# Attention's first keys, turn and queries between the pieces of the mixer's last scan, and the second sequence's ahead of the first scores

## The chip, the cores and the metric

The kernel runs on one core of one Trainium2 chip. The metric is device time in microseconds (us), from the first to the last work of the core. The engines are TensorE (PE, its weight loads PEld), VectorE (DVE), ScalarE (ACT), GpSimd (POOL) and SyncE (SP), which here only issues DMAs. Each engine runs its own instructions in order and waits on semaphores; a wait holds everything behind it on that engine.

## The reference

A decoder layer on x of shape (16, 256, 256) float32, with a second input ctx of the same shape:

```python
x = layernorm(x + mixer(x))            # conv of 4 taps, silu, a scan over the sequence, gate, W_out, + x
x = layernorm(x + xattn(x, ctx, ctx))  # 16 heads of 16; softmax(q k^T / 4) v, W_o
x = layernorm(x + ffn(x))              # top-1 of 8 experts, 640 slots each, relu

# in the mixer:
def step(h, u):
    h = h @ A.T + u * Bv
    return (h, h @ Cv)
_, s = jax.lax.scan(step, h0, jnp.swapaxes(x_ssm, 0, 1))
ssm_out = s[..., None] * xh + Dv * xh
y = (ssm_out * silu(gate)) @ W_out.T + b_out
```

The scan gives one number s for each sequence and position. Everything up to the experts is independent from sequence to sequence, so one sequence of 256 positions is the unit of work in attention.

## The kernel before

Three stages follow each other in the program: `mixer_in`, `attend` and `experts`.

`mixer_in` works on eight groups of two sequences: projections (L222), convolution on DVE, silu on ACT, gating on POOL. `inject` (L226) turns a group's xh into the scan's input u. The scan is done with matmuls for all 16 sequences at once after the last group: `w_end` gives the state at the end of each block of 16 positions into ps_gate (L315), four copies on DVE bring it to `ends` (L514), `w_loc` gives what a block adds itself (L322), `w_lag` what earlier blocks add (L326), DVE copies s_all (L523), TensorE transposes it (L332), DVE copies s_rows (L525) and signals `st_ready`, and SP stores it in four DMAs to scan_dram (L182). The first two sequences' scan was done earlier in the same way in ps_set (first_ends, first_scan), so that sequence 0's mixer_out (`first_out`, L277) and the first layer norm (r1, x1; L499 to L519) run here already, and sb, the scan row of sequences 0 and 1, is loaded from scan0_dram.

`attend` runs a software pipeline over steps n. Step n does, for sequence n: keys (`keys`, L824, in two halves m, the first of them at the end of the step before), the turn of x1 (a transpose through the identity, L852) and queries (L859), all of them through one PSUM bank, ps_d; for sequence n-1: scores for the row maxima (L881, eight pairs of heads, each followed by a maximum on DVE, L1301, for which the next pair waits) and values (L833); for sequence n+1: y on DVE (L1319), `mixer_out` (L844, two pieces t), r1, its statistics and x1 on DVE (L1333 to L1345) with POOL's power (L800) and POOL's x2b (L751, L753); for older sequences the transposed scores, exponentials, weighted values, output projection and router. The order on TensorE is written out by hand by h = 0 to 15 within a step.

Keys and queries do not go to the scores from ps_d. ACT adds the bias (L1056, `kq`), ACT rounds it to the high half (L1065), POOL makes the low half (L757), SP stores both halves to halves_dram (`store`, L678, two DMAs each) and loads them in another layout into kst and qst (`keys_in`, L659, `queries_in`, L671, four DMAs for each half `lo` of the heads). A `lo` half's scores wait for those loads. SP also issues load_s (sb, L648), load_x (xres, L635) and load_ctx (L642); ctx of sequence n+2 is loaded when keys and values of sequence n are done with the buffer. `half` is one buffer, so ACT's next rounding waits for the store before it.

At the head of `attend` the engines wait for the end of the mixer, and the value bias times W_o (L816, signals `setup_pe`) runs first:

```python
        pe.wait_ge(c["st_ready"], 2)
        pe.wait_ge(s["rstd1"], 1)
        for k in range(KD):
            mm = pe.matmul(ps_e[:, 0:D], c["bv_rep"][:, k, :], w["o"][:, k, :], start=(k == 0), stop=(k == KD - 1))
        mm.then_inc(s["setup_pe"], 1)
```

and the turn of step 0 waits at L977 to L980 for the set-up, among it `ones_in`, two DMAs from SP into kst (L685). SP's load functions wait for `setup_pe` (`settled`), too.

Of the kernel before, what the change touches and what calls it, by code (L numbers as in the profile page):

```python
# [71 lines left out]
def mixer_in(nc, block, T, PS, sem, c, dram):  # L72
# [33 lines left out]
    ps_gate = PS("ps_gate", [P, 2, 512], F32)  # L106
    ps_u = PS("ps_u", [P, 512], F32)
    ps_set = PS("ps_set", [P, 512], F32)
# [28 lines left out]
    def _(sp):  # L137
# [42 lines left out]
        sp.wait_ge(st_ready, 2)  # L180
        for cq in range(4):
            sp.dma_start(dram["scan"].rearrange("b (q c i) -> q b c i", q=4, c=4)[cq],  # L182
                         c["s_rows"][B * cq:B * (cq + 1), :].rearrange("p (c n) -> p c n", c=4)[:, :, 0:L]
                         ).then_inc(c["scan_out"], 16)
# [25 lines left out]
    def _(pe):  # L210
# [101 lines left out]
        pe.wait_ge(u_ready, NG)  # L312
        pe.wait_ge(gate_ready, MH * NG)
        for q in range(Q4):
            mm = pe.matmul(ps_gate[:, 0, 0:NC * B], w_end[:, q].rearrange("p r n -> p (r n)"),  # L315
                           u[:, q].rearrange("p c b -> p (c b)"), start=(q == 0), stop=(q == Q4 - 1))
        mm.then_inc(end_mm, 1)

        uc = u[:].rearrange("p q (cq c4) b -> p q c4 cq b", c4=4)
        for c4 in range(4):  # L320
            for q in range(Q4):
                pe.matmul(ps_xh[NS * c4:NS * (c4 + 1), 0, 0:4 * B], w_loc[:, q, :], uc[:, q, c4],  # L322
                          start=(q == 0), stop=False, skip_group_check=True)
        pe.wait_ge(ends_ready, 2)
        for lag in range(4):
            mm = pe.matmul(ps_xh[:, 0, lag * B:4 * B], w_lag[:, lag].rearrange("p c n -> p (c n)"),  # L326
                           ends[:, 0:4 - lag, :].rearrange("p c b -> p (c b)"),
                           start=False, stop=(lag == 3), skip_group_check=True)
        mm.then_inc(s_mm, 1)

        pe.wait_ge(s_ready, 2)
        pe.transpose(ps_gate[0:4 * B, 0, 0:P], s_all[:].rearrange("p c b -> p (c b)"), c["eye"][:]  # L332
                     ).then_inc(st_mm, 1)
# [59 lines left out]
    def _(dve):  # L393
# [117 lines left out]
        dve.wait_ge(end_mm, 2)  # L511
        for c4 in range(4):
            rows = slice(NS * c4, NS * (c4 + 1))
            last = nc.vector.tensor_copy(ends[rows], ps_gate[rows, 0, 0:NC * B].rearrange(  # L514
                "p (cq c4 b) -> p c4 cq b", c4=4, b=B)[:, c4])
        last.then_inc(ends_ready, 1)
# [5 lines left out]
        dve.wait_ge(s_mm, 2)  # L522
        nc.vector.tensor_copy(s_all[:], ps_xh[:, 0, 0:4 * B].rearrange("p (c b) -> p c b", b=B)).then_inc(s_ready, 1)  # L523
        dve.wait_ge(st_mm, 2)
        nc.vector.tensor_copy(c["s_rows"][:], ps_gate[0:4 * B, 0, 0:P]).then_inc(st_ready, 1)  # L525
        dve.wait_ge(st_ready, 2)
# [3 lines left out]
def attend(nc, block, T, PS, sem, c, dram):  # L530
# [64 lines left out]
    def run(eng, step, end=B + 4):  # L595

        for n in range(-1, FIRST):
# [33 lines left out]
    def _(sp):  # L631
# [49 lines left out]
        sp.wait_ge(c["st_mm"], 2)  # L681
        sp.wait_ge(c["scaled"], 5)
        sp.wait_ge(s["rstd1"], 1)
# [3 lines left out]
        sp.wait_ge(c["scan_out"], 128)  # L687

        def step(n, p):
            first = isinstance(n, int) and n < 0  # L690
            if on(n, -2) and not first:
                load_s(n + 2, p)
# [11 lines left out]
            if on(n, 0):  # L704
# [35 lines left out]
    def _(pool):  # L740
        pool.wait_ge(c["st_mm"], 2)
        pool.wait_ge(c["st_ready"], 2)
# [15 lines left out]

        def rstd2(j):
# [3 lines left out]
        def step(n, p):  # L763
            q = 1 - p
            if on(n, 0):
                split_lo(n, s["k_hi"], s["k_split"])
            if on(n, 4):
# [27 lines left out]
            if on(n, -1):  # L795
                if isinstance(n, int) and n == -1:
                    pool.wait_ge(s["vo_row"], 1)
                else:
                    pool.wait_ge(s["var1_ready"], n + 2)
                    nc.gpsimd.tensor_tensor(ve1[:], ve1[:], power[:], ALU.pow).then_inc(s["rstd1"], 1)  # L800
                pool.wait_ge(s["x1_done"], n + 2)
                nc.gpsimd.tensor_tensor(gated[:, 0:KT, bass.ds((n + 1) * S, S)], x1[:],
                                        c["b_o"][:, None, :].to_broadcast([P, KT, D]), ALU.add
                                        ).then_inc(s["x1_kept"], 1)
# [6 lines left out]
    def _(pe):  # L811
        pe.wait_ge(c["loaded"], 16 * len(c["loads"]))
        pe.wait_ge(c["st_ready"], 2)
        pe.wait_ge(s["rstd1"], 1)
        for k in range(KD):
            mm = pe.matmul(ps_e[:, 0:D], c["bv_rep"][:, k, :], w["o"][:, k, :], start=(k == 0), stop=(k == KD - 1))  # L816
        mm.then_inc(s["setup_pe"], 1)

        def keys(j, p, m):
            if m == 0:  # L820
# [1009 lines left out]
```

## Time and profile before

| what | us |
|---|---|
| median of 3 runs | 891.89 |
| lowest and highest | 891.1, 897.04 |
| the profiled execution, whole | 892.89 |
| its span on the core, first to last instruction | 891.1 |
| TensorE matmuls busy in the span | 799.7 (90%) |
| VectorE busy | 594.9 (67%) |
| ScalarE busy | 403.1 (45%) |
| mean granted TensorE clock | 0.948 of full |

How to read it: the shares are means over stages that differ. The granted clock has two levels, 0.5 (1.2 GHz) and 1.0 (2.4 GHz); a value between them is a stretch that held both. The change touches some 50 us, from the end of the mixer at about 133 to the second step of scores at about 182.

### The profile page before, as it was taken

The page shows a single profiled execution, that of the slowest core. Times are in us where ns is not written, and L with a number is a line of the kernel's source. Part 1 is how long each engine was busy: PE and PEld are TensorE (multiplying, and loading weights), DVE is VectorE, ACT ScalarE, POOL GpSimd, SP SyncE. Part 2 cuts the span into 40 slices and gives each one's busy share as a digit, 9 for nine tenths or more (in the row PEclk, how much of TensorE's full clock was granted, in tenths as well). Part 3 has the DMA queues.
Part 4 walks back from the last instruction along what each step waited for, and adds up shares of the span by engine and source line. Part 5 has one row for each costly group of instructions (what it writes and reads, how often), then busy time and mean ns, then how long its engine had stood idle before and what let it go on. Part 6 is the DMA issues. An engine that isn't in the chain of part 4 may idle for free. (4 is left out here: it accounts for less than half of the span.)

```text
span 891.1 us, 16520 instructions
## 1 busy us (share of the span) xinstructions
PE 799.7 (90%) x5722; PEld 628.8 (71%) x5722; DVE 594.9 (67%) x1452; ACT 403.1 (45%) x644; POOL 351.6 (39%) x288
## 2 busy tenths in 40 slices
PE   8998987788998999999999998875799999999993
PEld 6776765556666666666766665544699999999993
DVE  5889873556877777777787777644266666666653
ACT  5665642145554555555655546551244234423420
POOL 1332353333344444545445533224321454245423
PEclk9999997889999999999999999886699999999997
DMA  4112912544354644545545534130512433243100
GB/s 132 48 47 60 296 54 70 157 144 139 118 163 124 173 120 128 157 125 158 159 118 134 153 101 143 60 112 27 177 48 90 126 118 105 90 134 123 50 19 31
DMA packets 76081, 100.93 MB, mean 113 GB/s; under 512 B 11065, under 2 KB 63522, under 8 KB 76024
## 3 DMA queue, kind: packets, MB, share of 16 engines
q1 hardware_dynamic: 72568, 92.06, 34.7%
q0 software_dynamic: 3456, 8.13, 2.5%
q8 instruction: 33, 0.54, 0.3%
q14 instruction: 24, 0.20, 0.1%
HBM read 65.47 MB, written 35.74 MB: 114 GB/s over the span
## 5 line engine op out<-in xcount | busy, mean ns | idle before, releaser
L1301 DVE TENSOR_REDUCE nmax<-ps_m 128x4 f32<-128x1024 f32 x128 | 156.6, 1224 | 50.5 <-PE ps_m L881 38.4
L1099 ACT ACTIVATE pt<-ps_a 128x1024 f32<-128x1024 f32 x128 | 131.4, 1027 | 99.6 <-PE ps_a L891 75.8
L1574 ACT ACTIVATE hid<-ps_h 128x640 fp32r<-128x640 f32 x64 | 45.1, 705 | 147.0 <-PE ps_h L1502 147.0
L1502 PE MATMUL ps_h<-xt,w_hi 128*128 128x320 f32 x512 | 101.4, 321 | 1.0 <-DVE xt L1589 1.0
L881 PE MATMUL ps_m<-kst,qst 48*128 48x256 f32 x512 | 66.1, 337 | 28.1 <-DVE nmax L1301 24.3
L1624 DVE SCALAR_TENSOR_TENSOR hid<-ps_h,hid 128x640 fp32r<-128x640 f32 x64 | 52.8, 825 | 49.2 <-ACT hid L1574 48.7
L1674 POOL DMA_INDIRECT out_rows<-gated,token x40 | 49.9, 1247 | 88.6 <-issue 88.6
L881 PEld LDWEIGHTS ps_m<-kst,qst 48*128 48x128 f32 x512 | 39.6, 190 | 63.5 <-DVE nmax L1301 33.8
L1502 PEld LDWEIGHTS ps_h<-xt,w_hi 128*128 128x128 f32 x512 | 80.6, 193 | 4.2 <-DVE hid L1624 2.4
L757 POOL TENSOR_TENSOR half<-kq,half 128x512 fp32r<-128x512 f32 x32 | 41.5, 1296 | 100.9 <-ACT half L1065 100.9
L1516 PE MATMUL ps_y<-w,hid 128*128 128x512 f32 x320 | 80.1, 392 | 0.0
L194 POOL TENSOR_TENSOR gated<-xh,sgate 128x512 f32<-128x512 f32 x32 | 41.9, 1310 | 86.8 <-ACT xh L350 86.7
L453 DVE SCALAR_TENSOR_TENSOR conv<-ps_xh,taps,conv 128x510 f32<-128x510 f32 (+2 forms) x96 | 71.7, 747 | 3.4
L906 PE MATMUL ps_o<-pt,vals 128*32 128x256 f32 x1024 | 72.0, 401 | 0.0
L1516 PEld LDWEIGHTS ps_y<-w,hid 128*128 128x128 f32 x320 | 57.7, 189 | 10.3
L789 POOL DMA_INDIRECT rows_dram<-pay,dest x32 | 35.1, 1095 | 64.7 <-DVE dest L1267 56.0
L844 PE MATMUL ps_d<-w_out_sb,y 128*128 128x256 f32 x240 | 59.4, 393 | 1.4 <-ACT kq L1056 1.0
L1502 PE MATMUL ps_h<-xt,w_lo 128*128 128x320 f32 x256 | 59.2, 313 | 0.0
L891 PE MATMUL ps_a<-qst,kst 49*128 49x256 f32 x512 | 53.6, 287 | 2.2 <-ACT pt L1099 2.0
L844 PEld LDWEIGHTS ps_d<-w_out_sb,y 128*128 128x128 f32 x240 | 45.0, 197 | 8.3 <-issue 2.8
L1662 POOL TENSOR_TENSOR w<-gated,w 128x2048 fp32r<-128x2048 f32 x8 | 38.9, 4864 | 27.0 <-ACT w L1560 26.8
L1522 PEld LDWEIGHTS ps_y<-w,hid 128*128 128x128 f32 x320 | 43.0, 190 | 4.4 <-DVE hid L1624 1.9
(206 smaller groups left out, 1602.7 us busy)
## 6 DMA issues: line engine op xcount, KB each, us to landing
halves_dram<-half SPq DMA_DIRECT2D x64, 256.0 KB, 2.5
gated<-in_w SPq DMA_DIRECT2D x16, 1024.0 KB, 5.1
kst<-halves_dram SPq DMA_DIRECT2D x64, 128.0 KB, 2.7
qst<-halves_dram SPq DMA_DIRECT2D x64, 128.0 KB, 3.0
rows_dram<-blank SPq DMA_DIRECT2D x1, 5160.0 KB, 22.3
gated<-rows_dram SPq DMA_DIRECT2D x7, 645.0 KB, 4.3
x_raw<-in_x_t SPq DMA_DIRECT2D x8, 512.0 KB, 3.9
xres<-in_x SPq DMA_DIRECT2D x16, 256.0 KB, 3.4
```

The source lines that it names most:

```text
L453: op = nc.vector.scalar_tensor_tensor(out[:, :, late:S], ps[:, :, 0:S - late], taps[:, m, k:k + 1], out[:, :, late:S], ALU.mult, ALU.add)
L844: mm = pe.matmul(ps_d[:, t * D:(t + 1) * D], y[:, m, t * P:(t + 1) * P], w["out"][:, m, :], start=(m == 0), stop=(m == MH - 1), skip_group ...
L881: mm = pe.matmul(ps_m[:, side, t, :], qst[base:base + MR, p, k, t * P:(t + 1) * P], kst[base:base + MR, p, k, :], start=True, stop=True, s ...
L891: mm = pe.matmul(ps_a[:, side, t, :], kst[base:base + MR + 1, p, k, t * P:(t + 1) * P], qst[base:base + MR + 1, p, k, :], start=True, stop ...
L906: mm = pe.matmul(ps_o[VW * i:VW * (i + 1), g, :], vals[:, p, t, h, :], pt[:, h // 2 % 4, h % 2, t, :], start=(t == 0), stop=(t == KT - 1), ...
L1099: nc.scalar.activation(pt[:, k % 4].rearrange("p s t q -> p (s t q)"), ps_a[:].rearrange("p s t q -> p (s t q)"), ACT.Exp).then_inc(s["exp ...
L1301: nc.vector.tensor_reduce(nmax[:, q, :, :, h // 2].rearrange("p t s -> p s t"), ps_m[:], AX.X, ALU.max, negate=True).then_inc(s["max_done" ...
L1502: mm = pe.matmul(ps_h[:, f % 2, c2, 0:HC], w1[a][:, p, k, f * P:(f + 1) * P], xt[:, b, p, k, c2 * HC:(c2 + 1) * HC], start=(n == 0 and k = ...
L1516: pe.matmul(ps_y[:, (p + t) % 2, 0:2 * D], hid[:, HI, f, t * P:(t + 1) * P], w2[:, p, f].rearrange("p a d -> p (a d)"), start=(f == 0), st ...
L1574: nc.scalar.activation(hid[:, HI, f, :].rearrange("p (c n) -> p c n", c=2), ps_h[:, f % 2, :, 0:HC], ACT.Relu).then_inc(s["hid_hi"], 1)
L1624: nc.vector.scalar_tensor_tensor(hid[:, LO, f, :].rearrange("p (c n) -> p c n", c=2), ps_h[:, f % 2, :, 0:HC], 0.0, hid[:, HI, f, :].rearr ...
L1674: nc.gpsimd.indirect_dma_start(out=dram["out"], out_offset=bass.IndirectOffsetOnAxis(ap=token[:, p, t:t + 1], axis=0), in_=new[:, p, t, :] ...
```

## The change

In `mixer_in` the pieces of the last scan become functions that `attend` calls, on TensorE, DVE and SP. ps_set and ps_u exchange their banks, so that ps_d lies on ps_set, which is free once r1 is made.

On TensorE the new `first_step` takes the place of steps -1 and 0. It puts sequence 0's keys, turn and queries between the scan's pieces, then mixer_out and the first half of the keys of sequence 1. Step 1 begins with the second half of these keys, the turn and the queries of sequence 1, and no longer has them between its scores:

```diff
+        def first_step():
+            keys(0, 0, 0)
+            keys(0, 0, 1)
+            c["late_ends"](pe)
+            c["late_local"](pe)
+            for k in range(KD):
+                mm = pe.matmul(ps_e[:, 0:D], c["bv_rep"][:, k, :], w["o"][:, k, :], start=(k == 0), stop=(k == KD - 1))
+            mm.then_inc(s["setup_pe"], 1)
+            pe.wait_ge(s["k_out"], 1)
+            pe.wait_ge(s["x1_done"], 1)
+            turn(ps_d, x1, s["x1t_mm"])
+            c["late_lags"](pe)
+            pe.wait_ge(c["scaled"], 5)
+            queries(0, 0)
+            queries(0, 1)
+            c["late_turn"](pe)
+            mixer_out(1, 0)
+            mixer_out(1, 1)
+            keys(1, 1, 0)
+
         def step(n, p):
             q = 1 - p
+            second = isinstance(n, int) and n == 1
+            if second:
+                keys(1, 1, 1)
+                pe.wait_ge(s["setup_dve"], 2)
+                pe.wait_ge(s["vo_row"], 1)
+                pe.wait_ge(s["ones_in"], 32)
+                pe.wait_ge(c["st_ready"], 2)
+                pe.wait_ge(s["k_out"], 2)
+                pe.wait_ge(s["x1_done"], 2)
+                turn(ps_d, x1, s["x1t_mm"])
+                queries(1, 0)
+                queries(1, 1)
...
-                if h == 1 and on(n, 0):
+                if h == 1 and on(n, 0) and not second:
                     keys(n, p, 1)
...
-                if h == 3 and on(n, 0):
+                if h == 3 and on(n, 0) and not second:
...
-                if h == 6 and on(n, 0):
+                if h == 6 and on(n, 0) and not second:
...
-        run(pe, step, B + 1)
+        first_step()
+        run(pe, step, B + 1, 1)
```

On DVE the copies of the scan's ends move behind x1 of sequence 0, and y of sequence 1 stands between the scan's copies instead of in step 0:

```diff
-        dve.wait_ge(c["scaled"], 5)
-        dve.wait_ge(s["rstd1"], 1)
+        c["late_ends_out"](dve)
+        dve.wait_ge(s_in[1], 16)
+        for m in range(MH):
+            op = nc.vector.scalar_tensor_tensor(y[:, m, :], sb[:, 1], c["d_col"][:, m:m + 1], gated[:, m, S:2 * S],
+                                                ALU.add, ALU.mult)
+        op.then_inc(s["y_done"], 1)
+        c["late_states"](dve)
         dve.wait_ge(s["setup_pe"], 1)
         nc.vector.tensor_tensor(c["b_o"][:], c["b_o"][:], ps_e[:, 0:D], ALU.add).then_inc(s["vo_row"], 1)
+        c["late_rows"](dve)
```

On SP the scan's four stores leave the head of the queue for a place between sequence 0's query store and its keys_in, and the wait for them, with load_s of sequence 2, comes behind queries_in of sequence 0:

```diff
-        sp.wait_ge(c["st_mm"], 2)
         sp.wait_ge(c["scaled"], 5)
-        sp.wait_ge(s["rstd1"], 1)
+        sp.wait_ge(s["x1_done"], 1)
+        sp.wait_ge(s["k_mm"], 1)
...
-        sp.wait_ge(c["scan_out"], 128)
-
         def step(n, p):
...
                 store(n, p, 1, s["q_split"], q_st)
+                if start:
+                    c["late_store"](sp)
                 keys_in(n, p, 0)
...
                 queries_in(n, p, 0)
+            if start:
+                sp.wait_ge(c["scan_out"], 128)
+                load_s(2, 0)
```

On POOL the sum that keeps x1 of sequence 0 (L802) moves behind the low half of its keys, and the waits for `st_mm` and `st_ready` at the head go. ACT loses the waits for `st_mm`, `st_ready` and `rstd1` at its head; its order stays.

## Rows read from the trace of the kernel before

**Rows 1.** Busy time, settled stretch: length, five engines, clock, DMA share, GB/s.

```profile
256.00:283.00 27.00, 24.36 (x211) 17.69 (x210) 21.23 (x57) 14.66 (x26) 13.17 (x12) 1.00 0.47 142
```

**Rows 2.** TensorE's timeline, hand-over: start, length, operation, count, [idle before, releaser].

```profile
133.47 1.08 PE L232 MATMUL ps_u<-xh,w_ssm 128*32 128x128 f32 x32
135.04 1.99 PE L315 MATMUL ps_gate<-u,w_end 128*128 128x256 f32 x8 [0.49 <-ACT u L355]
136.97 1.39 PE L322 MATMUL ps_xh<-u,w_loc 128*32 128x64 f32 x32
138.29 1.06 PE L326 MATMUL ps_xh<-ends,w_lag 128*128 128x64 f32 x8
...
141.33 1.89 PE L824 MATMUL ps_d<-ctx,w_k_sb 128*128 128x256 f32 x8
145.34 0.63 PE L852 MATMUL ps_d<-eye,x 128*128 128x128 f32 x4 [2.12 <-DMA kst<-ones_r]
146.65 3.78 PE L859 MATMUL ps_d<-x1t,w_q_sb 128*128 128x256 f32 x8 [0.68 <-ACT x1t L1118]
151.45 6.04 PE L844 MATMUL ps_d<-w_out_sb,y 128*128 128x256 f32 x16 [1.02 <-ACT kq L1056]
158.37 1.10 PE L824 MATMUL ps_d<-ctx,w_k_sb 128*128 128x256 f32 x4 [0.88 <-DVE r L1333]
160.68 0.50 PE L881 MATMUL ps_m<-kst,qst 48*128 48x256 f32 x4 [1.21 <-DMA qst<-halves_dram]
```

**Rows 3.** The same timeline, through the first step of scores.

```profile
162.50 0.50 PE L881 MATMUL ps_m<-kst,qst 48*128 48x256 f32 x4 [0.26 <-DVE nmax L1301]
...
164.33 0.80 PE L881 MATMUL ps_m<-kst,qst 48*128 48x256 f32 x4
166.45 0.80 PE L881 MATMUL ps_m<-kst,qst 48*128 48x256 f32 x4 [1.32 <-DVE nmax L1301]
...
171.41 2.00 PE L833 MATMUL ps_d<-w_v_sb,ctx 128*128 128x256 f32 x8 [0.50 <-ACT kq L1056]
...
174.13 1.97 PE L844 MATMUL ps_d<-w_out_sb,y 128*128 128x256 f32 x8 [0.29 <-issue]
...
178.38 0.50 PE L881 MATMUL ps_m<-kst,qst 48*128 48x256 f32 x4
...
181.79 0.50 PE L881 MATMUL ps_m<-kst,qst 48*128 48x256 f32 x4 [1.31 <-DVE nmax L1301]
```

**Rows 4.** Busy time in slices of 2 us, columns as in rows 1.

```profile
148.00:150.00 2.00, 2.00 (x6) 1.35 (x4) 0.00 (x0) 0.00 (x0) 0.00 (x0) 0.50 0.33 114
...
160.00:162.00 2.00, 1.32 (x8) 0.97 (x8) 1.51 (x3) 0.00 (x0) 1.15 (x2) 1.00 0.79 236
162.00:164.00 2.00, 1.57 (x10) 1.01 (x8) 1.40 (x2) 1.46 (x3) 0.63 (x2) 0.76 0.85 213
```

**Rows 5.** Timelines of ACT, of DVE and of POOL, same stretch.

```profile
150.47 0.84 ACT L1056 ACTIVATE kq<-ps_d,bq 128x256 f32<-128x256 f32 x2 [3.87 <-PE ps_d L859]
...
157.53 0.69 DVE L1333 TENSOR_TENSOR r<-ps_d,x2b 128x512 f32<-128x512 f32 x1 [12.48 <-PE ps_d L844]
...
160.40 0.73 DVE L1345 TENSOR_SCALAR x<-r,mv,ve 128x256 f32<-128x256 f32 x2 [0.83 <-POOL ve L800]
...
168.43 1.67 DVE L1319 SCALAR_TENSOR_TENSOR y<-sb,d_col_sb,gated 128x256 f32<-128x256 f32 x4
...
152.03 1.26 POOL L757 TENSOR_TENSOR half<-kq,half 128x512 fp32r<-128x512 f32 x1 [5.85 <-ACT half L1065]
...
154.60 1.26 POOL L753 TENSOR_TENSOR x2b<-x2b,xres 128x512 f32<-128x512 f32 x1
```

**Rows 6.** Timeline of SP's DMA issues.

```profile
140.32 1.75 SPq L182 DMA_DIRECT2D scan_dram<-s_rows  x4
...
156.23 1.75 SPq L671 DMA_DIRECT2D qst<-halves_dram  x4
```

**Rows 7.** DMAs on halves_dram from 140 to 185, both directions: us to landing.

```profile
DMA to landing us min/median/max: 2.2/3.0/5.3
```

More of the change, by code:

```diff
@@ L178, in _, with late_store @@
             sp.dma_start(c["sb"][:, p], dram["scan0"][p:p + 1, :].to_broadcast([P, S])).then_inc(s["s_in" + str(p)], 16)
[L180 to L184, printed above, removed]
+        def late_store(sp):
+            sp.wait_ge(st_ready, 2)
+            for cq in range(4):
+                sp.dma_start(dram["scan"].rearrange("b (q c i) -> q b c i", q=4, c=4)[cq],
+                             c["s_rows"][B * cq:B * (cq + 1), :].rearrange("p (c n) -> p c n", c=4)[:, :, 0:L]
+                             ).then_inc(c["scan_out"], 16)
+        c["late_store"] = late_store
     @block.gpsimd
@@ L324, in _, with late_ends @@
[L324 to L333, printed above, removed]
+        def late_ends(pe):
+            pe.wait_ge(u_ready, NG)
+            pe.wait_ge(gate_ready, MH * NG)
+            for q in range(Q4):
+                mm = pe.matmul(ps_gate[:, 0, 0:NC * B], w_end[:, q].rearrange("p r n -> p (r n)"),
+                               u[:, q].rearrange("p c b -> p (c b)"), start=(q == 0), stop=(q == Q4 - 1))
+            mm.then_inc(end_mm, 1)
@@ new lines, in late_local, with late_lags @@
+        def late_local(pe):
+            uc = u[:].rearrange("p q (cq c4) b -> p q c4 cq b", c4=4)
+            for c4 in range(4):
+                for q in range(Q4):
+                    pe.matmul(ps_xh[NS * c4:NS * (c4 + 1), 0, 0:4 * B], w_loc[:, q, :], uc[:, q, c4],
+                              start=(q == 0), stop=False, skip_group_check=True)
+        def late_lags(pe):
+            pe.wait_ge(ends_ready, 2)
+            for lag in range(4):
+                mm = pe.matmul(ps_xh[:, 0, lag * B:4 * B], w_lag[:, lag].rearrange("p c n -> p (c n)"),
+                               ends[:, 0:4 - lag, :].rearrange("p c b -> p (c b)"),
+                               start=False, stop=(lag == 3), skip_group_check=True)
+            mm.then_inc(s_mm, 1)
@@ L510, in _ @@
         nc.vector.tensor_scalar(c["ve1"][:], c["mv1"][:, :, 1], EPS, None, ALU.add).then_inc(s["var1_ready"], 1)
[L511 to L516, printed above, removed]
         dve.wait_ge(s["rstd1"], 1)
@@ L593, in attend, with run @@
     FIRST, LAST = 6, B - 3
-    def run(eng, step, end=B + 4):
-        for n in range(-1, FIRST):
+    def run(eng, step, end=B + 4, start=-1):
+        for n in range(start, FIRST):
             step(n, n % 2)
@@ L686, in _ @@
                          c["ones_r"][:].bitcast(F32)).then_inc(s["ones_in"], 16)
-        sp.wait_ge(c["scan_out"], 128)
         def step(n, p):
             first = isinstance(n, int) and n < 0
-            if on(n, -2) and not first:
+            start = isinstance(n, int) and n == 0
+            if on(n, -2) and not first and not start:
                 load_s(n + 2, p)
@@ L766, in step @@
                 split_lo(n, s["k_hi"], s["k_split"])
+            if isinstance(n, int) and n == 0:
+                pool.wait_ge(s["vo_row"], 1)
+                keep_x1(0)
             if on(n, 4):
@@ L794, in step @@
                 residual(n + 1, q)
[L795 to L804, printed above, removed]
+            if on(n, -1) and not (isinstance(n, int) and n == -1):
+                pool.wait_ge(s["var1_ready"], n + 2)
+                nc.gpsimd.tensor_tensor(ve1[:], ve1[:], power[:], ALU.pow).then_inc(s["rstd1"], 1)
+                keep_x1(n + 1)
             if on(n, 3) and not late:
@@ L1314, in step @@
                     picked(n - 4)
-                if h == 7 and on(n, -1) and not first:
+                if h == 7 and on(n, -1) and not first and not (isinstance(n, int) and n == 0):
                     dve.wait_ge(s_in[q], use(n + 1, 16, q))
```

56 lines of the change are left out of this document (25 added, 31 removed).

## The prediction, made before the change was run

> **What bounds it now.** I read three views. First, the busy time by stage: a settled stretch of attention [rows 1] has TensorE busy 24.4 of 27 us at the full granted clock. Nothing in the change touches that stretch, so it can only shift it. Second, the timeline of TensorE where the mixer hands over to attention [rows 2]. Read the starts against the ends: from 133.47 to 181.79 [rows 2, 3] TensorE runs pieces of 1 to 6 us with waits between. The scan's last pieces follow one another, then sequence 0's keys, turn and queries, then mixer_out of sequence 1, and the first scores come only at 160.68. What ends the wait there is the transfer of sequence 0's queries [rows 2]. Third, the clock in slices of 2 us [rows 4]: in 148 to 150 it is 0.50, that is 1.2 of 2.4 GHz, and in 162 to 164 it falls to 0.76, on the way to half. It fell there after matmuls had filled 1.3 of 2 us with no gap above 1.21 us [rows 2, 4]. So this stretch is a serial chain through all engines, and what ends it is the second step of scores, at 181.79 [rows 3]. I take every gain or loss from the start of that row. From there on the programs are the same, each wait in them is on work that shifts along, and the sum is made against the profile's span of 891.1.
>
> **Sequence 0, moved forward.** TensorE is free at 133.47 + 1.08 = 134.55 [rows 2]. Keys of sequence 0 need r1, which the last mixer_out already released before, and a context loaded long since, so they start at once. The new order, all durations from [rows 2] at full clock: keys 1.89, ends 1.99, local 1.39, bias product 1.10 (four matmuls, as the row at 158.37), turn 0.63, lags 1.06, queries 2.00 (eight matmuls of that shape in the values row [rows 3]; the 3.78 at 146.65 is the same work at half clock [rows 2, 4]). The sum is 10.06, so queries end at 144.61. It is the full clock because TensorE has no gap in it: the key bias on ACT (0.84 [rows 5]) is over at 137.4, over three microseconds before the turn needs its bank; the copies of ends and states on DVE pass under the local and the query matmuls. Before, they ended at 150.43: 5.8 earlier. About 1.8 of that is clock, 2.1 is the wait for ones_r at the turn [rows 2], the rest is the scan's small waits, now filled. The scan's last transpose follows at 144.9.
>
> **SP's queue.** The scan's four stores (1.75 of issue [rows 6]) leave the head of the queue and stand now between the query store and keys_in. Before, from the query bias at 150.47 [rows 5] to the start of queries_in at 156.23 [rows 6] took 5.76, and from there to the first scores at 160.68 another 4.45. Now the bias starts at 144.61 + 0.12 = 144.73, and with 1.75 more the queries are in SBUF at 144.73 + 5.76 + 1.75 + 4.45 = 156.7. Behind these stores on SP wait keys_in, queries_in, the wait for scan_out and load_s(2); only the first two are on a path. The key store waits for load_x(1), which waits for the bias product at about 141; it lands by 144.5 by the median of 3.0 [rows 7], before ACT overwrites that tile at 145.6.
>
> **Sequence 1, put ahead of the scores.** This is the new path. Query bias ends at 145.57, mixer_out(1) starts at 145.71 (0.14 later, as 151.45 follows 151.31 [rows 2, 5]). TensorE was dense until then, so I take full clock: 2 x 1.97 = 3.94 [rows 3] instead of 6.04 [rows 2], end 149.65. DVE's r1 also needs POOL's x2b, whose three operations end 155.86 - 150.47 = 5.39 after the start of the query bias [rows 5], so at 150.12; r1 starts at 150.2. Keys start 0.84 after it (157.53 to 158.37 [rows 2, 5]), at 151.04, take 1.89 and their bias 0.96: 153.9. x1 is done 3.60 after r1 (157.53 to 161.13 [rows 5]), at 153.8. Turn 0.63, copy 0.68 (145.97 to 146.65 [rows 2]), queries 2.00 at full clock: first scores at 157.2. At half clock, the turn at most doubled (1.2) and queries 3.78: 159.6. Both are behind the transfer's 156.7, so the 1.75 on SP costs nothing; without this cover it would cost up to 1.75.
>
> **The first step of scores.** From first scores to 181.79 took 21.1 before [rows 2, 3]. It loses keys(1,1), the turn and the queries of sequence 1, and its first four scores then stand alone. At full clock a pair follows the last after 1.83 (162.50 to 164.33), at half after 2.12 (164.33 to 166.45) [rows 3]; DVE's maximum is the bound either way, so taking matmuls from between them saves nothing there. Full clock: 4 x 1.83 = 7.3 to the fifth; then DVE's y (1.67 [rows 5]) and a maximum give 3.0 to the sixth, with the values (2.00 [rows 3]) underneath; the last two with mixer_out take 2.7 and 2.4, and from the eighth to the next step 181.79 - 178.38 = 3.4 [rows 3]. Sum 18.8. With the clock at half from the second or third scores until the values have run: 2 x 1.83 + 2 x 2.12 = 7.9, then 0.8 + 3.8 = 4.6 with the values on the path, then 2.7, 2.4, 3.4. Sum 21.0.
>
> **Which clock.** In the new order TensorE between 149.65 and 155.3 has keys 1.89 and a turn, 2.5 of 5.7 us, and between the first four scores 0.5 of each 1.83. Both are thinner than what stood before the fall at 162 to 164 [rows 4]. By that nearest row I take half clock for sequence 1's queries, and again from the middle of the lone scores: 159.6 + 21.0 = 180.6, 1.2 us before 181.79. Ends: 157.2 + 18.8 = 176.0 (gain 5.8), and the loss below. The Trainium skill says otherwise: "TensorE: Matmul & The Clock Gate", section "Why this matters for your kernels", has the clock drop after a long idle gap between bursts of matmuls. No gap of the new start is long in that sense, so by that page the clock would hold and the gain be 5.8; the trace here does not agree, since the fall at 162 to 164 came with no gap above 1.21 us [rows 2, 4].
>
> **Other edits, at nothing.** ACT's, POOL's and DVE's dropped waits at their heads stand behind later ones; ones_r goes out earlier on SP; the kept x1 on POOL (1.3) runs while POOL waits for the query half; the memset on DVE moves behind the rows' copy, while DVE waits for mixer_out(1). The exchange of two banks in PSUM moves no work.
>
> **Rivals.**
> A, the clock holds at 2.4 GHz through keys(1) and the lone scores. For it: full clock right up to 160 to 162 [rows 4] at two thirds busy. Against: the new stretch is thinner. Gain 5.8, time 886.1.
> B, slower: the clock falls before sequence 1's keys. It decides if the fall comes before 151.0. Keys 3.78 instead of 1.89, turn and queries at half: scores at 161.4. Then four pairs at 2.12 (8.5), 4.6, a mixer_out piece also at half (2.7 + 1.1 = 3.8), 2.4, 3.4 = 22.7: 184.1, 2.3 later, 894.2; if mixer_out(1) too takes its old 6.04, 2.1 more, 896.3. For it: thin work from 149.65. Against: 15 us of dense work just before.
> C, hidden anyway: load_ctx(2) waits for the values of sequence 0, and queries_in(1) stands behind it on SP. Values end at 159.6 + 7.9 + 4.6 = 172.1, so queries_in starts near 172.6 and lands at 177.1, 3.5 before it is wanted. It needs a landing 3.5 longer; the longest here is 5.3 against a median of 3.0 [rows 7]. Then the step starts where it did: 891.9.
>
> **Numbers.** The span of 891.1 and the median of 891.89 are 0.8 apart; the gain goes on the median: 891.89 - 1.2 = 890.7. Chances: forecast (gain 0 to 3) 0.5, A 0.22, B 0.17, C 0.07, something unforeseen 0.04. The forecast alone is 889 to 892. The range takes in A (886.1, less the 0.8 by which two runs of one kernel differ) and most of B: 885.3 to 895.5. A measurement of this kernel tells about 1%, 8.9 us, from no change. None of A, B, C reaches that; beyond them are the losses of B carried into the next steps and a settled step that changes its length, so faster 0.03, within 0.92, slower 0.05.
>
> **What would show it.** Right: queries of sequence 0 ending near 144.6 in 2.0 us; first scores near 159.6 released by TensorE's own queries, not by a transfer; a granted clock of half in the new start and values of about 3.8 us; the second step of scores near 180.6, and steps after it as long as before. Wrong: second queries of 2.0 us and a step near 176 (A); keys(1) of 3.8 us (B); the second step released by a query transfer (C); or settled steps of another length, which no row here speaks of.

## The result, and the profile after

Over ten runs of each the changed kernel takes 887.49 us (884.97 to 890.62) and the kernel before 895.37 (891.1 to 897.04). The ratio is 0.9924, interval 0.9902 to 0.9946: 6.8 us faster, with 4.8 and 8.8 as the bounds. The profiled execution took 887.59, with a span of 885.8. (The medians themselves are 7.9 apart.) It is a real gain and under 1%. The size of the gain is not the forecast's: 1.2 us was forecast, less than a fifth of it.

The page of after, its span, busy times and clock:

```profile
span 885.8 us, 16515 instructions
...
PE 794.2 (90%) x5722; PEld 626.0 (71%) x5722; DVE 594.1 (67%) x1452; ACT 402.9 (45%) x644; POOL 351.7 (40%) x288
...
PEclk9999998789999999999999999885799999999997
```

The busy time is the old one but for TensorE's 799.7, which is now 794.2. The number of matmuls is the same, and the mean granted clock is 0.951 instead of 0.948.

TensorE's timeline of after through the hand-over, in the columns of [rows 2]:

```profile
126.56 5.31 PE L280 MATMUL ps<-w_out_sb,y 128*128 128x256 f32 x16 [3.63 <-DVE y L502]
...
132.81 1.99 PE L841 MATMUL ps_d<-ctx,w_k_sb 128*128 128x256 f32 x8
...
140.12 1.97 PE L876 MATMUL ps_d<-x1t,w_q_sb 128*128 128x256 f32 x8
...
143.10 3.69 PE L861 MATMUL ps_d<-w_out_sb,y 128*128 128x256 f32 x16 [0.91 <-ACT kq L1098]
148.94 2.40 PE L841 MATMUL ps_d<-ctx,w_k_sb 128*128 128x256 f32 x8 [2.14 <-DVE r L1381]
152.47 1.08 PE L869 MATMUL ps_d<-eye,x 128*128 128x128 f32 x4 [1.13 <-ACT kq L1098]
154.23 3.42 PE L876 MATMUL ps_d<-x1t,w_q_sb 128*128 128x256 f32 x8 [0.68 <-ACT x1t L1160]
157.57 0.50 PE L898 MATMUL ps_m<-kst,qst 48*128 48x256 f32 x4
...
166.28 3.78 PE L850 MATMUL ps_d<-w_v_sb,ctx 128*128 128x256 f32 x8
...
178.46 0.50 PE L898 MATMUL ps_m<-kst,qst 48*128 48x256 f32 x4 [1.37 <-DVE nmax L1349]
```

The second step of scores starts at 178.46 instead of 181.79 [rows 3], 3.3 earlier. Of these, 1.6 are older than the hand-over: mixer_out of sequence 1's mixer (L280) starts at 126.56, before at 128.16. So the hand-over itself gains 1.7. The other 2 us of the two spans' 5.3, and more in other runs, must lie behind 178.46, where the programs are the same. One row shows it. The turn of the maxima (ps_e from nmax) runs twice in each of the sixteen steps that have it. Its group in before, before again (a run below) and after: operation, count, shortest, median and longest in ns, start of the first and of the last:

```profile
L869 PE MATMUL ps_e<-eye,nmax x32: 269/270/353, 182.2 to 577.9; 128*16 128x128 f32 x32
```

```profile
L869 PE MATMUL ps_e<-eye,nmax x32: 269/270/278, 185.4 to 581.6; 128*16 128x128 f32 x32
```

```profile
L886 PE MATMUL ps_e<-eye,nmax x32: 269/270/278, 178.9 to 571.6; 128*16 128x128 f32 x32
```

From the first to the last: 395.7 and 396.2 before, 392.7 after. The settled steps got 3 us shorter; what follows them to the end of the span takes 313.2 us before and 314.2 after, which gives 1 back. Two steps stand out. (Steps 6 to 13 are the loop, two steps to a pass; the others are written out.) From turn to turn, step 7 of before takes 28.1 us (28.3 in the second trace) and step 14 takes 28.5 (28.5); after has 26.9 and 26.6 there. The granted clock of before falls in both, and that of after does not fall at all between 192 and 556. Windows of before: stretch, length, five engines, clock, DMA share, GB/s:

```profile
313.00:317.00 4.00, 3.94 (x22) 1.89 (x22) 3.02 (x9) 0.89 (x2) 1.48 (x2) 0.57 0.03 6
511.00:515.00 4.00, 4.00 (x21) 3.01 (x20) 2.76 (x9) 1.72 (x4) 1.29 (x2) 0.57 0.39 131
```

What stands ahead of such a fall is a late VectorE. Its timeline in step 14 of before, then TensorE's, with start, length, operation and [idle before, releaser]:

```profile
506.43 0.74 DVE L1194 BATCH_NORM_STATS2 st<-pay 128x6 f32<-128x256 f32 x2
507.28 0.18 DVE L1201 BATCH_NORM_AGGREGATE mv<-st 128x2 f32<-128x6 f32 x1
507.69 0.18 DVE L1201 BATCH_NORM_AGGREGATE mv<-st 128x2 f32<-128x6 f32 x1 [0.23 <-issue]
507.91 0.99 DVE L1221 TENSOR_SCALAR ve<-mv 128x2 f32<-128x2 f32 x1
508.81 1.21 DVE L1301 TENSOR_REDUCE nmax<-ps_m 128x4 f32<-128x1024 f32 x1
```

```profile
510.08 0.50 PE L881 MATMUL ps_m<-kst,qst 48*128 48x256 f32 x4 [0.79 <-DVE nmax L1301]
...
510.75 3.38 PE L859 MATMUL ps_d<-x1t,w_q_sb 128*128 128x256 f32 x8
```

The same operations in after:

```profile
501.54 0.74 DVE L1242 BATCH_NORM_STATS2 st<-pay 128x6 f32<-128x256 f32 x2
502.39 0.25 DVE L1249 BATCH_NORM_AGGREGATE mv<-st 128x2 f32<-128x6 f32 x2
502.67 0.17 DVE L1269 TENSOR_SCALAR ve<-mv 128x2 f32<-128x2 f32 x1
502.75 1.22 DVE L1349 TENSOR_REDUCE nmax<-ps_m 128x4 f32<-128x1024 f32 x1
```

```profile
504.34 0.50 PE L898 MATMUL ps_m<-kst,qst 48*128 48x256 f32 x4
...
505.01 1.99 PE L876 MATMUL ps_d<-x1t,w_q_sb 128*128 128x256 f32 x8
```

Between the two operations that aggregate the statistics (bn_aggr) VectorE of before waits 0.23 us for nothing that the profile shows ("issue"), and a tensor_scalar on two numbers takes 0.99 instead of 0.17. From the stats to the maximum it needs 2.38 instead of 1.21. The scores wait 0.79 for that maximum, where in after they do not wait, and the queries behind them take 3.38 at half clock instead of 1.99. The long step 7 has the same shape: at the end of step 6, 3 us ahead of it, VectorE pauses between stats and aggregate in before, and not in after:

```profile
308.86 0.76 DVE L1194 BATCH_NORM_STATS2 st<-r 128x6 f32<-128x256 f32 x2
310.07 0.25 DVE L1201 BATCH_NORM_AGGREGATE mv<-st 128x2 f32<-128x6 f32 x2 [0.46 <-DVE st L1194]
```

```profile
305.74 0.75 DVE L1242 BATCH_NORM_STATS2 st<-r 128x6 f32<-128x256 f32 x2
306.60 0.25 DVE L1249 BATCH_NORM_AGGREGATE mv<-st 128x2 f32<-128x6 f32 x2
```

These pauses stand at the same instructions in both traces of before: in the first half of the loop's body, and in the first step behind the loop. The one in the loop comes back in its later passes, at half the length, and a third one stands in step 5, ahead of the loop; after has none of them:

```profile
266.56 0.17 DVE L1238 FIND_INDEX8 where<-top,lg 128x8 uint32<-128x8 f32 x1 [0.21 <-issue]
...
365.30 0.25 DVE L1201 BATCH_NORM_AGGREGATE mv<-st 128x2 f32<-128x6 f32 x2 [0.23 <-DVE st L1194]
```

None of the work around them was touched. What the change did to VectorE there is to move it: ahead of the loop the new program has three instructions fewer, all of them waits (1989 in the whole trace instead of 1992), so every later instruction of VectorE stands three places earlier in its code.

### The profile page after: what moved, and what is told of

Its sections match the earlier page's. It is cut to its first block and busy times, and to the rows that moved or that the text cites. A ratio compares the mean times of both kernels' runs of the same rounds, so it can differ in the third digit from the quotient of the medians.

```text
span 885.8 us, 16515 instructions
## 1 busy us (share of the span) xinstructions
PE 794.2 (90%) x5722; PEld 626.0 (71%) x5722; DVE 594.1 (67%) x1452; ACT 402.9 (45%) x644; POOL 351.7 (40%) x288
## 5 line engine op out<-in xcount | busy, mean ns | idle before, releaser
L861 PE MATMUL ps_d<-w_out_sb,y 128*128 128x256 f32 x240 | 57.0, 381 | 1.0 <-ACT kq L1098 0.9
L1710 POOL TENSOR_TENSOR w<-gated,w 128x2048 fp32r<-128x2048 f32 x8 | 38.9, 4864 | 26.9 <-ACT w L1608 26.8
```

The source lines that it names most:

```text
L861: mm = pe.matmul(ps_d[:, t * D:(t + 1) * D], y[:, m, t * P:(t + 1) * P], w["out"][:, m, :], start=(m == 0), stop=(m == MH - 1), skip_group ...
```

## The experiments

Eleven more runs were made, in three sets: both kernels once more and nine variants. Kernels of a set share the runs of the kernel before. Ratios are to before, with their intervals. "Hand-over" is from the start of the last mixer_out of the mixer (L277 before, L280 after) to the first turn of the maxima; "settled" is from the first to the last start of that turn, as in the row above.

| kernel | median, us | ratio to before | mixer_out starts | hand-over | settled |
|---|---|---|---|---|---|
| before | 895.4 | | 128.2 | 54.1 | 395.7 |
| before again | 897.5 (one) | | 128.1 | 57.3 | 396.2 |
| bank_only | 895.5 | 1.001 [0.9992, 1.0028] | 127.7 | 55.4 | 396.3 |
| seq1_only | 894.7 | 0.999 [0.9971, 1.001] | 128.2 | 56.4 | 397.0 |
| before_dve_m3 | 891.7 | 0.9964 [0.9948, 0.9981] | 128.2 | 54.0 | 389.6 |
| after_dve3 | 891.8 | 0.9975 [0.9957, 0.9992] | 127.7 | 53.1 | 395.5 |
| after | 887.5 | 0.9924 [0.9902, 0.9946] | 126.6 | 52.3 | 392.7 |
| after again | 887.8 | 0.9909 [0.9882, 0.9937] | 126.2 | 55.2 | 393.1 |
| seq0_only | 888.2 | 0.9925 [0.9902, 0.9948] | 126.6 | 53.2 | 390.0 |
| filled | 887.5 | 0.9919 [0.9893, 0.9946] | 127.8 | 52.7 | 390.0 |
| stores_last | 888.5 | 0.9926 [0.9904, 0.9947] | 128.8 | 53.3 | 389.9 |
| resid_first | 887.8 | 0.9921 [0.9902, 0.9941] | 129.4 | 51.5 | 391.8 |
| warm_resid | 887.1 | 0.9912 [0.9886, 0.9938] | 126.5 | 52.2 | 391.7 |

**Both kernels again.** The first question was what of the difference comes back.

> The kernel before once more, unchanged, for a second trace. Theory L: its hand-over takes 55 to 59 us in a typical execution, with more of it at half the clock than in the first trace, and its mixer and its settled steps take within 1.5 us of what the new kernel's take. Theory S: the hand-over takes 53 to 54 us again and the steps from the first maxima transpose to the last 395 to 398, 3 us or more above the new kernel's.

> The changed kernel once more, unchanged, for a second trace and the same chip as the next three. The first trace puts the hand-over (start of the last first_out matmuls to the second step of scores) at 51.9 us against 53.6 before, a gain of 1.7, while the medians lie some 7 us apart. Theory L (luck of one trace): the hand-over gains more in most executions than in the two first traces, because the trace of before was of its fastest run; then this trace again shows about 52 us, at most 1.5 off, and settled steps as long as before. Theory S (settled steps): the gain outside the hand-over belongs to the new kernel; then its 16 steps, from the first maxima transpose to the last, again take about 392.6 us where before took 395.6.

The settled part came back on both sides (396.2, 393.1), and so did VectorE's pauses in before and their absence in after. The hand-over didn't: 57.3 and 55.2, 3 us longer than in the first traces of either, so one trace of it is worth no more than that. In the second trace of after, sequence 1's keys took 3.65 instead of 2.40, at half clock, and the first scores came 32.4 after mixer_out's start instead of 31.0.

**Sequence 0 alone.** The scan in pieces with sequence 0's keys, turn and queries between them, and sequence 1's left where they were:

```diff
             if second:
-                keys(1, 1, 1)
                 pe.wait_ge(s["setup_dve"], 2)
...
-                turn(ps_d, x1, s["x1t_mm"])
-                queries(1, 0)
-                queries(1, 1)
...
-                if h == 6 and on(n, 0) and not second:
+                if h == 6 and on(n, 0):
```

> Only the first half of the change: sequence 0's keys, turn and queries between the scan's pieces, and mixer_out and the first half of the keys of sequence 1 after them; the second half of these keys, the turn and the queries of sequence 1 stay between the first scores, as before. Theory F (the forward move of sequence 0 brings the gain; the hoist of sequence 1 only swaps a wait for a serial chain): the first scores start when sequence 0's queries land, about 156 in the changed kernel's time instead of 157.6, and the step of scores takes about 21 as before, so the second step starts at 177 to 178.5 and the time is the changed kernel's within 2 us. Rival H (the hoist brings it): the second step starts near 181, the time is 2.5 us or more above the changed kernel's.

888.2: as fast as the whole change. The first scores come earlier (28.2 after mixer_out's start instead of 31.0) and the first step takes that back (to the turn 25.0 instead of 21.3), so moving sequence 1's queries ahead of the scores is no gain and no loss that these runs can tell.

**Sequence 1 alone.** The other part by itself, in the kernel before, with VectorE's program as it was:

```diff
+            second = isinstance(n, int) and n == 1
+            if second:
+                keys(1, 1, 1)
+                pe.wait_ge(s["k_out"], 2)
+                pe.wait_ge(s["x1_done"], 2)
+                turn(ps_d, x1, s["x1t_mm"])
+                queries(1, 0)
+                queries(1, 1)
...
-                if h == 6 and on(n, 0):
+                if h == 6 and on(n, 0) and not second:
```

> The kernel before with one part of the change alone: the second half of the keys, the turn and the queries of sequence 1 stand ahead of the first scores; the scan stays in one piece, VectorE's instructions keep their places. Theory D: the hand-over may gain or lose up to 2 us (the 3.8 us of queries leave the first step of scores, which goes from 21 to 18 or 19 us, and stand in front of it, k0 +32.5 becomes 34 to 36), the settled part stays 395.6 to 396.1, so 894 to 897. Rival C: the settled part falls to 393 as in the changed kernel, 892 or less.

No change, and a settled part of 397.0. The first scores came 34.4 after mixer_out's start, 1.9 later than before, and the step from there to the turn was 22.0.

**The clock kept up.** Matmuls without use in the changed kernel's gaps: four behind the scan's last pieces, and some ahead of sequence 1's keys, its queries and its scores:

```diff
+        def filler(count):
+            for _ in range(count):
+                pe.matmul(ps_a[:, 0, 0, :], eye[:], w["o"][:, 0, :], start=True, stop=True, skip_group_check=True)
```

> The changed kernel with extra matmuls, whose result nobody reads, in the waits of the new start: four while TensorE waits for r1 of sequence 1, two before its turn, one before its queries, and two after each of the first four pairs of scores. Theory C (the clock is the price, rival A of the prediction is what holding it would give): the granted clock stays at 1.0 from 134 to 176, keys of sequence 1 take 1.9, its queries 2.0, the values 2.0; first scores at about 156, the second step of scores at 174 to 175.5, and the time is 3 to 4 us below the changed kernel's. Rival N: the extra matmuls cost what the clock gives, or the maxima on VectorE bound the step anyway; the time is within 1 us of the changed kernel's or above.

It did most of what rival A asks for: the granted clock is 1.00 from 131 to 168, past the first five scores. After and filled, windows as above:

```profile
150.00:158.00 8.00, 6.20 (x21) 4.03 (x19) 0.86 (x3) 2.36 (x5) 3.21 (x3) 0.57 0.57 179
```

```profile
150.00:158.00 8.00, 7.42 (x36) 5.29 (x37) 2.93 (x8) 2.89 (x6) 3.21 (x3) 1.00 0.67 200
...
168.00:176.00 8.00, 6.83 (x22) 5.00 (x23) 3.56 (x3) 0.00 (x0) 0.00 (x0) 0.57 0.54 146
```

The first scores came 28.3 after mixer_out's start, and the way from there to the turn grew to 24.4. What stopped it is VectorE's y. It took 4.75 us beside three operations of POOL, the maximum behind it came late, TensorE waited for that, and then the clock fell at 168. VectorE's y and TensorE's sixth scores in filled:

```profile
163.23 4.75 DVE L1376 SCALAR_TENSOR_TENSOR y<-sb,d_col_sb,gated 128x256 f32<-128x256 f32 x4
```

```profile
169.17 0.80 PE L898 MATMUL ps_m<-kst,qst 48*128 48x256 f32 x4 [3.28 <-DVE nmax L1358]
```

Of the 5.8 us that I gave rival A nothing can be measured: 887.5. No run kept POOL away from y and held the clock at once.

**VectorE's place.** The test of the pauses: the kernel before with five waits taken out that an earlier wait of VectorE, or its own order, already covers, which moves its later instructions three places ahead, to where the changed kernel has them; and the changed kernel with six waits more on what is long there, which moves them three places back:

```diff
-        dve.wait_ge(st_ready, 2)
...
-        dve.wait_ge(c["scaled"], 5)
-        dve.wait_ge(s["rstd1"], 1)
...
         dve.wait_ge(s["setup_dve"], 2)
-        dve.wait_ge(c["scaled"], 5)
-        dve.wait_ge(s["vo_row"], 1)
```

```diff
-        dve.wait_ge(c["loaded"], 16 * len(c["loads"]))
+        for _ in range(7):
+            dve.wait_ge(c["loaded"], 16 * len(c["loads"]))
```

> The kernel before, with four redundant waits of VectorE taken out ahead of the loop over the sequences, so that every later instruction of VectorE stands three places earlier, where it stands in the changed kernel; all work, its order and the other engines stay. Theory D (the settled steps are shorter in the changed kernel because VectorE's pauses, 0.46 us ahead of a bn_aggr in step 7 and 0.23 + 0.8 us in step 14, come from the place of its instructions in its code and are gone from there): steps 28.3 and 28.5 become 26.6 to 27, the clock does not fall there, first to last of the sixteen turns of the maxima 392.6 to 393.0 instead of 395.6 to 396.1, and the time is about 3 us under the kernel before (892). Rival C (the changed hand-over itself makes the later steps shorter, by when the engines enter them): 395.6 to 396.1 and the time of before (895.4). Rival P (the place of TensorE's instructions, which the change shifts too): as C.

> The changed kernel with six redundant waits of VectorE put at the start of the attention, so that every later instruction of VectorE stands three places later, where it stands in the kernel before. Theory D: the pauses come back in steps 7 and 14 (steps of 28.0 and 28.5), the clock falls there for 3.4 us each, settled part 395.6 to 396.1 instead of 392.6 to 393.0, and the time is 3 us over the changed kernel (891). Rivals C and P: no change, settled part 392.6 to 393.0 and 887.5 to 888.

(The first of these expectations counts four: the wait on `scaled` stood twice. Two waits can share one instruction; the traces have 1989 and 1992 instructions of VectorE.) Both went as the theory of the place says. The kernel before lost 3.2 us (1.7 to 4.7) and its settled part fell to 389.6. The changed kernel went from 887.5 and 887.8 to 891.8 and its settled part rose to 395.5. The turn's groups, the kernel before moved ahead, and the changed kernel moved back:

```profile
L868 PE MATMUL ps_e<-eye,nmax x32: 269/270/278, 182.2 to 571.8; 128*16 128x128 f32 x32
```

```profile
L886 PE MATMUL ps_e<-eye,nmax x32: 269/270/277, 180.8 to 576.3; 128*16 128x128 f32 x32
```

In the changed kernel moved back, the pauses are there again, at the same instructions and with the same lengths to 0.01 us:

```profile
308.92 0.25 DVE L1250 BATCH_NORM_AGGREGATE mv<-st 128x2 f32<-128x6 f32 x2 [0.46 <-DVE st L1243]
...
505.33 0.18 DVE L1250 BATCH_NORM_AGGREGATE mv<-st 128x2 f32<-128x6 f32 x1 [0.23 <-issue]
505.55 1.00 DVE L1270 TENSOR_SCALAR ve<-mv 128x2 f32<-128x2 f32 x1
```

One part of the expectation failed. I had put the cost on the clock's two falls in steps 7 and 14. In this trace (and in that of seq1_only) the pauses are there and the clock holds in both steps, yet the settled part is as long: steps 5, 6 and 14 take 27.3, 27.3 and 27.4 instead of 26.5, 26.9 and 26.6 in the kernel before moved ahead, and the last one 26.6 instead of 23.6. In step 5 the pause of 0.21 brings the last quarter of VectorE's y beside a POOL operation: y takes 2.68 to 2.70 there in all five traces with before's place, and 1.67 in the eight others. In the last step the clock fell for longer, from 553 on:

```profile
553.00:568.00 15.00, 12.75 (x83) 8.75 (x82) 8.21 (x29) 5.74 (x11) 3.12 (x3) 0.54 0.24 72
```

```profile
553.00:568.00 15.00, 12.04 (x115) 7.91 (x113) 9.63 (x31) 6.95 (x12) 4.21 (x4) 0.89 0.20 62
```

(the changed kernel moved back, and the kernel before moved ahead). So the place decides the length of the settled part, in five traces with before's place (395.5 to 397.0) against eight with the new one (389.6 to 393.1); in which step the clock then takes its share differs from trace to trace.

**The bank exchange.** In all four traces of kernels with the old banks the granted clock was 0.50 at 10 to 12 us and the last mixer_out of the mixer began at 128.1 or 128.2; in the six with the new ones the view had 1.00 there.

```diff
     ps_gate = PS("ps_gate", [P, 2, 512], F32)
+    ps_set = PS("ps_set", [P, 512], F32)
     ps_u = PS("ps_u", [P, 512], F32)
-    ps_set = PS("ps_set", [P, 512], F32)
```

> The kernel before with the change's exchange of two PSUM banks (ps_u and ps_set) alone. The mixer of sequence 0 and 1 ends at 128.1 to 128.2 in the four traces of kernels without the exchange, and in each of them the granted clock is 0.50 at 10 to 12 us; in the six traces with it the granted clock is 1.00 there, and the mixer ends at 126.2 to 129.4. Theory X (the exchange takes that fall away): granted clock 1.00 at 10 to 12 us, first_out of sequence 1 starts at 126.2 to 127.8, time 0.5 to 1.5 us under before. Theory D (the places of VectorE's instructions, and the hand-over, are all of the gain): settled part 395.4 to 396.9, hand-over 54 to 57, and the time of before; a fall at 10 to 12 us as before, 128.1.

Windows of before and of bank_only:

```profile
10.00:12.00 2.00, 2.00 (x7) 1.51 (x5) 1.76 (x9) 1.86 (x2) 0.00 (x0) 0.50 0.82 305
```

```profile
10.00:12.00 2.00, 2.00 (x8) 1.62 (x7) 1.76 (x9) 0.85 (x1) 0.00 (x0) 1.00 0.82 284
```

The view has 1.00 now, but I had read it wrongly: the clock's record of this trace begins only at 11.1 us, and up to there pairs of matmuls take 1.05 instead of 0.63:

```profile
10.01 1.05 PE L222 MATMUL ps_gate<-x_hi,w_in_lo 128*128 128x512 f32 x2
```

mixer_out started at 127.7, and the time did not move. The next run, stores_last, had the new banks and the fall. So the exchange is not the cause, and the 1.6 us at the start of the mixer are of the kind that differs from run to run. mixer_out begins at 126.2 to 126.6 in the four traces without slow pairs at the start, at 127.7 or 127.8 in the three with slow ones up to 11 us, and at 128.1 to 129.4 in the six with slow ones up to 12 to 14. The changed kernel and those of its variants that share its program up to there (all but warm_resid) are in all three groups.

**SP's stores.** The scan's stores behind sequence 0's queries:

```diff
-                if start:
-                    c["late_store"](sp)
                 keys_in(n, p, 0)
...
             if start:
+                c["late_store"](sp)
                 sp.wait_ge(c["scan_out"], 128)
```

> The changed kernel with the four stores of the scan on SP's queue behind the loads of sequence 0's queries instead of ahead of the loads of its keys. My step that these stores cost nothing, since sequence 0's keys and queries are in SBUF at 156.7 and the first scores wait for TensorE's own queries of sequence 1: first scores at +31 to +32.4 after first_out as in the changed kernel, 887.5 to 888. Rival (the 1.9 us that the stores take on SP's queue are on the path): first scores 1.5 to 1.9 us earlier, 886. On the other side: the scan's states for sequence 2 and the rows sb come 2 to 3 us later, and the gate of sequence 2 (y) in the first step of scores with them, up to 2 us more.

First scores 31.5 after mixer_out's start, 888.5: the stores were covered, as the prediction had it.

**POOL's order.** x2b of sequence 1 ahead of the subtraction for sequence 0's queries:

```diff
                 keep_x1(0)
+                residual(1, 1)
...
-            if on(n, 0) and on(n, -1):
+            if on(n, 0) and on(n, -1) and not (isinstance(n, int) and n == 0):
                 residual(n + 1, q)
```

> The changed kernel with POOL's two additions for x2b of sequence 1 (1.27 and 1.26 us) ahead of its subtraction for the queries of sequence 0. My step that the second sequence's keys wait for r1, and r1 for POOL's x2b (4.50 us of waiting): r1 ends at 145.5 to 146.5 instead of 148.8, the keys follow the mixer's output with under 0.5 us of idle time instead of 2.1, the first scores come 1.5 to 2 us earlier (k0 +29 to +30.5) unless sequence 0's queries in SBUF, stored 0.7 us later, are then last (k0 +30.5 to +31), and the time falls by 0.5 to 2 us, to 886 to 887. Rival: the load of xres, not POOL's order, is what is late, or the step of scores grows by what was won: no change, 887.5 to 888.

VectorE's r1, in after and here:

```profile
148.10 0.69 DVE L1381 TENSOR_TENSOR r<-ps_d,x2b 128x512 f32<-128x512 f32 x1 [4.50 <-POOL x2b L772]
```

```profile
149.89 0.69 DVE L1382 TENSOR_TENSOR r<-ps_d,x2b 128x512 f32<-128x512 f32 x1 [3.43 <-PE ps_d L862]
```

What r1 waits for is now TensorE. TensorE's timeline there:

```profile
150.73 1.97 PE L842 MATMUL ps_d<-ctx,w_k_sb 128*128 128x256 f32 x8 [1.07 <-DVE r L1382]
...
158.64 0.50 PE L899 MATMUL ps_m<-kst,qst 48*128 48x256 f32 x4 [1.52 <-DMA qst<-halves_dram]
```

The wait ahead of the keys fell from 2.14 to 1.07, keys and queries then ran at the full clock, and the first scores stopped at sequence 0's queries coming from DRAM, 29.3 after mixer_out's start. The hand-over, 51.5, is the shortest of all, but 887.8 is the changed kernel's time. As in filled, y then met all three operations of POOL, and took 4.70.

**And a filled start.** The same, with four more matmuls of zeros while TensorE waits for the first weights:

```diff
-        for _ in range(10):
+        for _ in range(14):
             pe.matmul(ps_set[:, 0:P], still, still, start=True, stop=True, skip_group_check=True)
```

> The changed kernel with POOL's x2b ahead of the queries' subtraction (the kernel resid_first) and with fourteen instead of ten matmuls of zeros at its start, which fill TensorE's 1.9 us of waiting for the first weights (6.2 to 8.1 us). If the slow matmuls at the start (1.05 instead of 0.63 us for two, from the first in three of six traces of changed kernels, 3 to 4 us long) come from that wait: none of them, first_out of sequence 1 at 126.2 to 126.6 where resid_first had 129.35, and 1 us less on average, 886.5 to 887. Rival: the slow matmuls come whatever TensorE did before, 887.8.

mixer_out at 126.5 and no slow matmul at the start, in one trace; 887.1 can't be told from resid_first's 887.8. No version here beats the changed kernel by what can be measured.

## Why the prediction was right or wrong

**The hand-over: right step by step in one trace, with some luck.** Counted from mixer_out's start (128.16 in the trace I used, 126.56 in after). All these are of the first trace of after. Queries of sequence 0 end: forecast 144.61, that is 16.5 after it; measured 15.5, in 1.97 us at full clock. mixer_out 3.94; measured 3.69. r1 bounded by POOL's x2b: yes, 4.50 of waiting for it. Queries of sequence 1 at half clock, 3.78; measured 3.42 with the clock at 0.57. First scores 31.4 after it, released by TensorE's own queries; measured 31.0. Values at 3.78: measured 3.78. From first scores to the second step 21.0; measured 20.9. Two terms were off and hardly show in the sum: sequence 1's keys took 2.40 instead of 1.89, and y 3.46 instead of 1.67, under values at half clock. The second trace of after, with keys of 3.65, first scores at 32.4 and 22.1 from there to the second step, misses these forecasts. Gain of the hand-over 1.2; measured 1.7 in the first traces, and on the mean of the traces with the same hand-over 1.7 as well (52.3, 55.2 and 53.1, mean 53.5, against 54.1, 57.3, 54.0 and 55.4, mean 55.2), with 3 us between traces of either group. At equal places of VectorE's instructions, after_dve3 against before, the time gives 2.2 (0.7 to 3.8). The other pair with equal places, after against before_dve_m3, ran in different sets; its medians are 4.2 apart.

**The step that failed** is the first one: "Nothing in the change touches that stretch, so it can only shift it". On it rested "steps after it as long as before", and the last sentence named settled steps of another length as what no row there spoke of. The change did touch the stretch: it took three instructions of VectorE away ahead of it. The prediction had these under "Other edits, at nothing": "ACT's, POOL's and DVE's dropped waits at their heads stand behind later ones" prices what a wait waits for, and not where it leaves the instructions behind it. The two-way test gives that 3.2 us in the kernel before, and about 4 in the changed one. With the hand-over's 2.2 it makes 5.4 of the 6.8 to 8.1 measured, with the other pair's 4.2 it would make 7.4; the intervals meet, and how the rest is shared stays open. I read one settled stretch [rows 1] for all of them; a table of the steps' lengths would have shown two of 28.1 and 28.5 us between steps of 26.6 to 27.4, with a pause on VectorE that no dependence explains.

**The base.** 891.89 was the median of three runs; over ten runs and more of each set the kernel before takes 895.0 to 895.4. A gain of 1.2 from 895.37 is 894.2. That the forecast time of 890.7 came within 3.2 of the result is luck, two misses of opposite effect: a base 3.5 too low and, between the medians, a gain 6.7 too small.

**Rival A** fell twice. The clock did not hold (0.57 in 150 to 158), and where it was made to hold up to 168, in filled, the price of 5.8 was wrong. From the first to the fifth scores it took 7.4, as priced (7.3). From the fifth to the sixth it took 5.7 instead of 3.0, for a y of 4.75 that the sum has at 1.67. TensorE waited 3.28 of that, the clock fell, and the rest of the step took 10.8 instead of 8.5. So the sum lacked what y costs beside POOL, and with it the fall. As to the rule of the Trainium skill in "TensorE: Matmul & The Clock Gate", section "Why this matters for your kernels", that the clock drops after a long idle gap: in the new start the traces lean its way more than I granted. The clock fell while the keys ran behind a wait of 2.14 us (after), of 2.22 (stores_last) and of 3.28 (after again), and the keys ran at the full clock behind 0.35 (filled) and 1.07 (resid_first). In the settled steps of before it fell with no wait above 0.95 us near it, and there the trace doesn't agree.

**Rivals B and C.** Of B there was a part: sequence 1's keys took 2.40 instead of 1.89, and 3.65 in the second trace, near B's 3.78. C didn't come; the second step was released by VectorE's maximum. SP's stores and the bank exchange cost nothing, as said.

## What to carry to other kernels

An edit also moves what it doesn't touch: the engine's later instructions stand elsewhere in its code, and pauses of a few tenths of a microsecond come and go with that. Before a gain of under 1% is put down to an edit, run it against a kernel that has only the shift (some waits more or fewer that are already met). And look at each step of a loop by its length, the first pass and the step behind the loop above all, not at one step for all.

## What the runs showed of the hardware that I had not expected

VectorE pauses at fixed places of its program: 0.21, 0.46 and 0.23 us, the last with one operation of 0.99 instead of 0.17 behind it. They are repeated to 0.01 us in all five traces with the same places, and gone in the eight in which everything is moved by three instructions. Counted in the traces from 0, waits included and the loop's body once, they stand ahead of VectorE's instructions 447, 575 and 703, which are 128 apart. With three instructions fewer these numbers fall on a wait, an operation of the sequencer and a wait, and no pause is to be seen. This speaks for the way in which the code is fetched, but that is argued and not shown. The profile does not say what the engine waited for; at 319 and 831, the next numbers at the same distance, no pause is seen; and the pause at 575 comes back at 0.21 to 0.23 in the loop's three later passes, although between 345 and 505 us the DMA view of before has no packet of its instruction queues.

A pause costs more than its length: 0.46 and about 1.2 us in two places, with smaller ones, became 3 to 4 us, since a stretch of half clock follows in the same trace, there or later.

VectorE's y is four operations. Each takes 0.48 us by itself, and up to 1.54 when it starts while a tensor_tensor of POOL is under way; all 38 long ones in the thirteen traces stand beside one. In the first step of after y took 3.46 instead of 1.67, beside two additions of POOL of 1.27 and 1.33. In the second trace of the same kernel POOL was ahead by then, and y took 1.66:

```profile
165.32 3.46 DVE L1367 SCALAR_TENSOR_TENSOR y<-sb,d_col_sb,gated 128x256 f32<-128x256 f32 x4
```

```profile
166.96 1.66 DVE L1367 SCALAR_TENSOR_TENSOR y<-sb,d_col_sb,gated 128x256 f32<-128x256 f32 x4
```

In after it cost nothing, since TensorE had values at half clock to run meanwhile; in filled it cost a wait of 3.28.
